# Row maxima of the attention scores over two PSUM banks in one instruction

## The edit

Banks 3 and 4 become one tensor of two banks. `maxpass(p)` fills both with two matmuls for neighbouring groups of 128 rows, and `maximum(p)` reduces both in one instruction to two columns of `mx8`. The pair is the unit of the semaphores: the matmuls of pair p wait until pair p-1 is reduced. In the steps, DVE reduces a pair after the PL of each even step, and PE fills the next at the end of each odd step.

```diff
 CB = 64
 BW = 512
 ROW_STEP = 28
-LEAD = 6
+PAIRS_AHEAD = 2
 PAD_STEPS = (5, 8, 11, 14, 17, 20, 25)
 ZW = C + 2
 NB = N // BW
 MC = N // 128
+MP = MC // 2
 Z_STEPS, SCALE_STEPS, BACK_STEP, ADD_STEP = (5, 9), (7, 11), 13, 15
 NS, NPH, NPL = 3, 6, 4
 DIRECT = (MC // 2 - 1, MC - 1)
...
         w3, at = place("w3", at, [C, TAPS, C])
         wkv, at = place("wkv", at, [C, 2 * C])
-        bank = [ctx.enter_context(nc.psum_tensor(f"bank{i}", [128, BW], f32)) for i in range(8)]
+        bank = [ctx.enter_context(nc.psum_tensor(f"bank{i}", [128, BW], f32)) for i in range(3)]
+        psA = ctx.enter_context(nc.psum_tensor("bank34", [128, 2, BW], f32))
+        bank += [psA[:, 0, :], psA[:, 1, :]] + [ctx.enter_context(nc.psum_tensor(f"bank{i}", [128, BW], f32)) for i in range(5, 8)]
         psT = (bank[2], bank[3], bank[6], bank[7])
-        psS, psA, psYH, psYL, psZ = bank[0:NS], bank[3:5], bank[5], bank[6], bank[7]
+        psS, psYH, psYL, psZ = bank[0:NS], bank[5], bank[6], bank[7]
...
         def ahead(m):
-            return m // MC + 1, m % MC
+            return m // MP + 1, m % MP
         def blocks(engine, b, one):
...
                     pe.matmul(bank[k % 2][:, :], wth2[:, :], xk, start=True, stop=True).then_inc(th_ready, 1)
                     if k >= 1:
                         pe.wait_ge(phL_done, b * NB + k)
-                        maxpass(b * NB, 0, 4 * k - 4)
-                        maxpass(b * NB, 0, 4 * k - 3)
+                        maxpass(b * NB, 0, 2 * k - 2)
                     if k >= 2:
                         pe.wait_ge(phL_done, b * NB + (k - 1))
                     pe.matmul(bank[(2, 5)[k % 2]][:, :], wph2[:, :], xk, start=True, stop=True).then_inc(ph_ready, 1)
                     if k >= 1:
-                        maxpass(b * NB, 0, 4 * k - 2)
-                        maxpass(b * NB, 0, 4 * k - 1)
+                        maxpass(b * NB, 0, 2 * k - 1)
                     if k >= 2:
                         pe.wait_ge(g_done, b * NB + (k - 1))
                     else:
...
                                          wg[:, :], start=True, stop=True)
                     last.then_inc(g_ready, 1)
                 pe.wait_ge(phL_done, (b + 1) * NB)
-                for s in range(MC - 4, MC):
-                    maxpass(b * NB, 0, s)
-
-
-            def maxpass(g, j, s):
-                if s >= 2 or not is_first(j):
-                    pe.wait_ge(a_used, g * MC + (s - 1))
-                k, t = divmod(s, 4)
-                pe.matmul(psA[s % 2][:, :], ThH[:, j * BW + t * 128:j * BW + (t + 1) * 128], PhS[:, k * BW:(k + 1) * BW],
-                          start=True, stop=True).then_inc(a_ready, 2)
+                for p in range(MP - 2, MP):
+                    maxpass(b * NB, 0, p)
+
+
+            def maxpass(g, j, p):
+                if p >= 1 or not is_first(j):
+                    pe.wait_ge(a_used, g * MP + p)
+                k, t = divmod(2 * p, 4)
+                for s in range(2):
+                    last = pe.matmul(psA[:, s, :], ThH[:, j * BW + (t + s) * 128:j * BW + (t + s + 1) * 128], PhS[:, k * BW:(k + 1) * BW],
+                                     start=True, stop=True)
+                last.then_inc(a_ready, 1)
             def rows(g):
...
                         outputs(g - 1, 1 - par, Z_STEPS.index(i))
                     if i == BACK_STEP and not is_first(j):
                         back(g - 1)
-                    if not is_last(j):
-                        to, s = ahead(T + LEAD)
-                        if to < NB:
-                            maxpass(g + (to - j), to, s)
                     pe.wait_ge(ph_done, g * MC + (i + 1))
                     if i == 0 and not is_first(j):
                         pe.wait_ge(yH_saved, g)
                     if i in DIRECT:
                         pe.matmul(psYL[0:CB + 1, :], onecol[:, :], PH[:, T % NPH, :], start=False, stop=False)
                     pe.matmul(psYH[:, :], gA[:, i, 1:2 * CB + 1], PH[:, T % NPH, :], start=i == 0, stop=i == MC - 1).then_inc(pvH_done, 1)
+                    if T % 2 == 1:
+                        to, p = ahead((T + 1) // 2 + PAIRS_AHEAD)
+                        if to < NB:
+                            maxpass(g + (to - j), to, p)
                 if is_last(j):
                     pe.wait_ge(pl_done, (b + 1) * NB * MC)
                     low(b, NB * MC - 1)
...
                 plain(pe)
                 keep_warm(bank[0], 6)
                 rows(b * NB)
-                for s in range(2):
-                    maxpass(b * NB + 1, 1, s)
+                maxpass(b * NB + 1, 1, 0)
                 pe.wait_ge(thL_done, (b + 1) * NB)
                 pe.wait_ge(phA_done, (b + 1) * NB)
                 pe.wait_ge(row_written, b * NB + 1)
                 scores(0)
                 scores(1)
-                for s in range(2, LEAD):
-                    maxpass(b * NB + 1, 1, s)
+                for p in range(1, PAIRS_AHEAD + 1):
+                    maxpass(b * NB + 1, 1, p)
                 keep_warm(psYL, 4)
                 blocks(pe, b, one)
                 layers(b)
...
                 for k in range(NB):
                     ck = slice(k * BW, (k + 1) * BW)
                     if k >= 1:
-                        maximum(b, 0, 4 * k - 4)
-                        maximum(b, 0, 4 * k - 3)
+                        maximum(b, 0, 2 * k - 2)
                     v.wait_ge(thH_done, b * NB + (k + 1))
                     v.tensor_tensor(ThL[0:CB, ck], bank[k % 2][0:CB, :], ThH[0:CB, ck].bitcast(f32), ALU.subtract).then_inc(thL_done, 1)
                     if k >= 1:
-                        maximum(b, 0, 4 * k - 2)
-                        maximum(b, 0, 4 * k - 1)
+                        maximum(b, 0, 2 * k - 1)
                     v.wait_ge(phH_done, b * NB + (k + 1))
                     v.tensor_tensor(PhS[CB:128, ck], bank[(2, 5)[k % 2]][CB:128, :], PhS[CB:128, ck].bitcast(f32), ALU.subtract).then_inc(phL_done, 1)
                     v.wait_ge(gh_done, b * NB + (k + 1))
                     v.tensor_tensor(gA[:, 4 * k:4 * k + 4, CB + 1:2 * CB + 1], bank[6 + k % 2][:, 0:4 * CB].rearrange("p (s k) -> p s k", s=4),
                                     gA[:, 4 * k:4 * k + 4, 1:CB + 1].bitcast(f32), ALU.subtract).then_inc(g_done, 1)
-                for s in range(MC - 4, MC):
-                    maximum(b, 0, s)
-
-
-            def maximum(b, j, s):
-                k, t = divmod(s, 4)
-                v.wait_ge(a_ready, b * (2 * NB * MC) + (2 * (j * MC + s + 1) + START))
-                v.reduce_max(mx8[:, j % 2, t, k:k + 1], psA[s % 2][:, :], AX.X).then_inc(a_used, 1)
+                for p in range(MP - 2, MP):
+                    maximum(b, 0, p)
+
+
+            def maximum(b, j, p):
+                k, t = divmod(2 * p, 4)
+                v.wait_ge(a_ready, b * (NB * MP) + (j * MP + p + 1 + START))
+                v.reduce_max(mx8[:, j % 2, t:t + 2, k], psA[:, :, :], AX.X).then_inc(a_used, 1)
             def maxima(b, j):
-                v.wait_ge(a_used, b * (NB * MC) + (j + 1) * MC)
+                v.wait_ge(a_used, b * (NB * MP) + (j + 1) * MP)
                 v.reduce_max(psZ[:, 0:4], mx8[:, j % 2, :, :], AX.X)
                 v.reduce_max(mxHL[:, :, 0].bitcast(f32r), mx8[:, j % 2, :, :], AX.X).then_inc(mx_step, 1)
                 v.wait_ge(mx_step, b * NB + (j + 1))
...
                     v.tensor_tensor(PL[:, T % NPL, :], psS[T % NS][:, :], PH[:, T % NPH, :].bitcast(f32), ALU.subtract).then_inc(pl_done, 1)
                     if i == 0 and not is_first(j):
                         save_low(b, j - 1)
-                    to, s = ahead(T + LEAD - 1)
-                    if to < NB:
-                        maximum(b, to, s)
-                        if s == MC - 1:
-                            maxima(b, j + 1)
+                    if T % 2 == 0:
+                        to, p = ahead(T // 2 + PAIRS_AHEAD)
+                        if to < NB:
+                            maximum(b, to, p)
+                            if p == MP - 1:
+                                maxima(b, j + 1)
                     if i in SCALE_STEPS and not is_first(j):
                         scaled(b, j - 1, SCALE_STEPS.index(i))
                     if i == ADD_STEP and not is_first(j):
...
             with v.Fori(0, B) as b:
                 prep(b)
                 maxima(b, 0)
-                for s in range(LEAD - 1):
-                    maximum(b, 1, s)
+                for p in range(PAIRS_AHEAD):
+                    maximum(b, 1, p)
                 blocks(v, b, one)
                 layer1(b)
                 layer2(b)
```

## What the kernel has to compute

```python
xf = x.reshape(B, C, H * W)                       # 8 x 128 x 4096
theta = jnp.einsum('kc,bcn->bkn', w_theta, xf)    # 64 rows each
phi = jnp.einsum('kc,bcn->bkn', w_phi, xf)
g = jnp.einsum('kc,bcn->bkn', w_g, xf)
attn = jax.nn.softmax(jnp.einsum('bkn,bkm->bnm', theta, phi), axis=-1)
y = jnp.einsum('bnm,bkm->bkn', attn, g)
out = jnp.einsum('ck,bkn->bcn', w_last, y).reshape(B, C, H, W)
return out + x
```

## The kernel as it stood

| what | value |
|---|---|
| time, median of 3 runs | 6238.78 us (6230.79 to 6245.25) |
| profiled execution | 6261.03 us, span 6259.1 us |
| granted TensorE clock, mean | 0.982 |
| PE busy | 5934.5 us, 95% |
| DVE busy | 4321.5 us, 69% |
| ACT busy | 3744.1 us, 60% |
| POOL busy | 3030.6 us, 48% |
| chain that ended last, by engine | PE 82%, DVE 7%, issue 5%, ACT 5% |
| 851 to 1190 us (blocks of the second image) | PE busy 332.32, DVE 319.27, ACT 292.24, POOL 291.58 us |

### One profiled run, no edit

One profiled execution on the slowest core, in us unless ns is written; L12 is line 12 of the kernel. 1 busy time (PEld: TensorE's weight loads), 2 busy tenths in 40 slices (PEclk: granted clock), 3 DMA queues, 4 the chain that ended last, 5 costly groups with the idle time before them and its releaser, 6 DMA issues.

```text
span 6259.1 us, 128223 instructions
## 1 busy us (share of the span) xinstructions
PE 5934.5 (95%) x37720; PEld 4649.7 (74%) x37720; DVE 4321.5 (69%) x8510; ACT 3744.1 (60%) x7171; POOL 3030.6 (48%) x3196
## 2 busy tenths in 40 slices
PE   7999999999999999999999999999999999999999
PEld 5777967778577786778867788677886778867788
DVE  7963689636896468954689546895468954689546
ACT  5864468644686446864368644686436864468643
POOL 5870258602586026860268602686126861268512
PEclk9999999999999999999999999999999999999999
DMA  0000000000000000000000000000000000000000
GB/s 28 1 1 1 1 28 1 1 1 1 28 1 1 1 7 22 1 1 1 5 24 1 1 1 13 16 1 1 1 13 16 1 1 1 18 11 1 1 1 14
DMA packets 22914, 42.59 MB, mean 7 GB/s; under 512 B 3965, under 2 KB 5703, under 8 KB 22343
## 3 DMA queue, kind: packets, MB, share of 16 engines
q1 hardware_dynamic: 22343, 35.75, 1.8%
HBM read 18.96 MB, written 16.78 MB: 6 GB/s over the span
## 4 chain that ended last, share of the span: by engine, by line
PE 82%; DVE 7%; issue 5%; ACT 5%; DMA 1%; SPq 0%; POOL 0%; DVEq 0%; ACTq 0%; POOLq 0%
PE bank L326 8%; PE bank L339 8%; PE bank L528 7%; PE bank L340 7%; PE bank L399 7%; PE bank L369 7%; PE bank L421 4%; PE bank L609 4%; PE bank L639 4%; PE bank L289 2%; DVE mx L988 2%; PE bank L589 2%; PE bank L599 1%; PE bank L650 1%; PE bank L441 1%
## 5 line engine op out<-in xcount | busy, mean ns | idle before, releaser
L1026 DVE TENSOR_TENSOR PL<-bank,PH 128x512 fp32r<-128x512 f32 x2048 | 1391.5, 682 | 99.9 <-ACT PH L789 99.1
L988 DVE TENSOR_REDUCE mx<-bank 128x1 f32<-128x512 f32 x2048 | 1383.4, 681 | 93.3 <-PE bank L326 92.8
L789 ACT ACTIVATE PH<-bank 128x512 fp32r<-128x512 f32 x2048 | 1223.8, 598 | 145.6 <-ACT bank L779 19.3
L779 ACT ACTIVATE bank<-bank 128x512 f32<-128x512 f32 x2048 | 1207.1, 589 | 151.0 <-PE bank L340 148.5
L1325 POOL TENSOR_TENSOR sumA<-sumA,PH 128x512 f32<-128x512 f32 x896 | 1174.7, 1311 | 115.7 <-ACT PH L789 111.5
L1325 POOL TENSOR_TENSOR sumB<-sumB,PH 128x512 f32<-128x512 f32 x768 | 996.0, 1297 | 33.6 <-ACT PH L789 33.4
L326 PE MATMUL bank<-PhS,ThH 128*128 128x512 f32 x2048 | 832.5, 413 | 55.3 <-DVE PhS L977 31.2
L339 PE MATMUL bank<-ThH,PhS 128*128 128x512 f32 x2048 | 837.6, 409 | 38.6 <-DVE PL L1026 36.2
L399 PE MATMUL bank<-PH,gA 128*128 128x512 f32 x2048 | 816.2, 399 | 1.3 <-ACT YH L772 1.3
L369 PE MATMUL bank<-PL,gA 128*65 128x512 f32 x2048 | 812.9, 397 | 1.7 <-DVE PL L1026 1.3
L340 PE MATMUL bank<-ThL,PhA 66*128 66x512 f32 x2048 | 812.4, 397 | 0.0
(11 more groups left out here) (246 smaller groups left out, 11846.1 us busy)
## 6 DMA issues: line engine op xcount, KB each, us to landing
X_sb<-x SPq DMA_DIRECT2D x64, 256.0 KB, 3.9
out<-oo SPq DMA_DIRECT2D x64, 256.0 KB, 3.0
w<-w SPq DMA_DIRECT2D x1, 576.0 KB
w<-w SPq DMA_DIRECT2D x1, 288.0 KB
wkv<-wkv SPq DMA_DIRECT2D x1, 128.0 KB
dnm_sb<-dnm SPq DMA_DIRECT2D x1, 69.0 KB
wlastH_sb<-wlastH SPq DMA_DIRECT2D x1, 65.0 KB
ident_sb<-ident SPq DMA_DIRECT2D x1, 64.0 KB
```

Source lines behind the costliest of these rows:

```text
L779: act.activation(psS[T % NS][:, :], psS[T % NS][:, :], ACT.Exp).then_inc(exp_done, 1)
L789: act.activation(PH[:, T % NPH, :], psS[T % NS][:, :], ACT.Copy).then_inc(ph_done, 1)
L988: v.reduce_max(mx8[:, j % 2, t, k:k + 1], psA[s % 2][:, :], AX.X).then_inc(a_used, 1)
L1026: v.tensor_tensor(PL[:, T % NPL, :], psS[T % NS][:, :], PH[:, T % NPH, :].bitcast(f32), ALU.subtract).then_inc(pl_done, 1)
```

## On the chip

The kernel now needs 1.1% more time.

The changed kernel takes 6309.92 us (median of four runs, 6301.3 to 6322.47), the one before 6242.01 us beside it. The ratio is 1.0111, with a 95% interval of 1.0090 to 1.0132: 68 us slower. The profiled execution took 6301.3 us at a mean granted clock of 0.988, against 0.982 before, so the clock is not what was lost. It is most of why these two executions lie only 40 us apart: in the later layers, whose code is the same, TensorE stood at the lower of its two clock levels (1.2 in place of 2.4 GHz) for 123 us of the profile before and for 72 us of this one, and they took 22 us less.

The account below looks back on a forecast made before the run. The prediction took TensorE to bound the blocks, VectorE only some steps after a block begins, and VectorE to bound prep. Blocks -10 us and prep +29 us sum to +19 us, 6258 us, range 6207 to 6318.

Parts of the forecast that it names:

- prep with +29 us: In prep: longer first fill and new refill wait, less shorter reductions; 0.45 us lost a piece, 29 us over 64.
- the attention blocks with -10 us: In the blocks: at most 0.4 us a block comes back, 26 us over 64, about half eaten; counted -10 us.
- VectorE's saving: On VectorE: a pair occupies 1.13 us in place of 1.20, 72 us over 2048 steps, almost none on the path.
- the allowance for the odd steps: In the blocks: a single pair in flight brings VectorE later to odd steps, eating half the recoverable 26 us.
- The risk named beside the sum: In pairs of steps: the single pair stalls TensorE by 0.05 us each, giving 6310 us; no separate chance.

## Review

### Why the prediction was right in direction and wrong about the cause

The forecast was 6258 us, 19 us slower, range 6207 to 6318; the kernel became 68 us slower, 6310 us against 6242. Direction and range held. Of the two terms of the sum, prep with +29 us was about right, and the attention blocks with -10 us had the wrong sign: they lost 43 us and are the main cause.

**The main cause.** In the attention blocks, VectorE's work now comes in lumps: one two-bank reduction that occupies about 1.14 us stands ahead of the PL of every odd step (PL is the low part that VectorE forms in each step), and TensorE needs that PL for scores three steps on. By itself this costs 0.20 us a block. Where another piece of about 0.6 us stands beside it, the save of the low-part sums YL at the start of a block and the addition of the result to X behind step 15, the PL comes later than TensorE can wait, and TensorE stops. A block grew from 42.73 to 43.65 us, about 0.7 at the start and 0.24 behind step 15; that makes 43 of the 68 us. When those two pieces were cut to 8 columns in both kernels, the pairs cost 0.20 us a block in place of 0.92, and where only the save was whole, 0.71. So the collision is shown, not only argued, for 0.72 of the 0.92 us. The 0.20 that stay lie at the start of the block, and what makes them was not tried apart.

**VectorE's saving.** The prediction took a pair to occupy 1.13 us in place of 1.20. It does: a pair lasts 1216 ns by itself, against 681 for one bank, and the next instruction starts 1.13 to 1.14 us after it. VectorE's busy time fell by 54 us, where 72 had been reckoned. That the saving is almost all off the path was right too: in the middle of a block two steps take 2.33 us, ten matmuls end to end.

For this the Trainium skill (Perfetto Trace Analysis, "Optimizing Scalar/DVE Operations") says that grouping into larger operations can improve throughput if the engine is saturated, and gives about 125 ns of overhead for a VectorE instruction on PSUM. The trace shows 0.06 to 0.07 us saved for each pair, about half; and in the blocks of one image VectorE was busy for 319 of 339 us and TensorE for 332, so VectorE, though nearly full, was not the engine that set the length, where the gain would have been needed.

**The blocks, predicted -10 us, measured +43.** The step that failed was the allowance for the odd steps. It said that with a single pair in flight VectorE reaches the odd steps later and that this eats half of the 0.4 us a block that could come back at most: 0.2 us. It cost about 1 us. Some 0.1 us of steps paced by VectorE behind the start of a block did come back, but the delay was never added up in the steps where VectorE has a further piece to do. Before, the save and one reduction put PL 1.20 us behind the start of the save; with the pair it is 1.74. And TensorE fills two banks ahead of the last low-part matmul of the block before, in place of one, so that VectorE waits 0.39 us before the save in place of 0.24.

**What the grouping costs.** With the order of the changed kernel kept, but two reductions of 512 and each bank given free by itself, a block took 44.41 us. That kernel executes the same instructions in the blocks as the one before, in another order on TensorE and on VectorE: the grouping costs 1.68 us a block, and the single instruction returns 0.76 of it. It also speaks against the rival that TensorE loses because both banks are released together: without that the block got longer. How much TensorE's own order costs, two fills in one step and none in the next, was not tried apart.

**Prep, predicted +29 us, by the trace +23.** Prep is the stretch that forms the projections and the maxima of the first block. The forecast for each of its pieces was a fill longer by one matmul (0.23 us) ahead of the first pair, and a new wait of 0.35 for the refill behind ThL, the low part of one projection; less the shorter reductions, 0.45 us a piece. The measured waits grew by 0.15 and 0.24 us and a piece by 0.32; the mechanism is right and the sizes were too large. With pairs in prep alone, the medians of the whole kernel differ by only 0.08% (-0.02 to 0.19%). Its executions had been granted more clock, 0.9875 against 0.985; at the same granted clock it is some 15 us slower, which agrees with the 23 us of prep less 9 us that came back between prep and the first save. Why those came back is open.

**The risk named beside the sum.** It gave 6310 us, the measured time, for a stall of 0.05 us in each pair of steps. The number fits by accident: pairs of steps in the middle of a block do not stall; two places in each block do.

**What stayed untested.** Reducing the pairs in odd steps was expected to help and took 6396.93 us: it recovered 0.32 us at the start of a block and lost more in other crowded steps, most plainly where the refill stands behind output matmuls, with VectorE idle 1.09 us twice a block. A second pair in flight could not be tried, since all eight banks are taken.

### What to carry to other kernels

Before two instructions are merged on an engine that is not the bottleneck, list for each result that the bottleneck waits for what stands ahead of it in the queue; here a saving of 0.06 us for each pair did not pay for a result that came 0.5 us later. Count it in the crowded steps, where once-a-block work stands beside the merged instruction, and not in the average step. A single buffer of double size also makes each refill wait longer at both ends, as prep shows (0.15 and 0.24 us a piece). And where the difference is a few tenths of a per cent, compare executions at the same granted clock: here a clock lower by 0.001 went with some 4 to 5 us more.
